# A second norm applied by ScalarE instead of VectorE, and its followers one unit later

## The chip, the cores and the metric

The kernel runs on one core of one Trainium2 chip. The metric is the device time of one execution in microseconds (us). The kernel before the change takes 211.42 us, the median of two runs (211.34 and 211.49). A core has five engines that work side by side, each through its own list of instructions and strictly in the order of that list: PE (TensorE, matmuls and transposes), DVE (VectorE), ACT (ScalarE), POOL (GpSimd) and SP (SyncE, which here only issues DMA transfers).

## The reference

`x` and `ctx` are 8 x 256 x 128 (batches, positions, channels). All matrices are float32. The program computes one block of a transformer:

```
ln(x)  = (x - mean) / sqrt(var + 1e-5)
x      = x + attention(ln(x), ctx, ctx)          # 16 heads of 8, causal, biases, output projection
h      = ln(x)                                   # the second norm
p      = softmax(h @ router_w.T)                 # 16 experts
gate   = the four largest p of each row, zero elsewhere
x      = x + sum over 2 shared experts of  gelu(h @ up) @ down
           + sum over 16 routed experts of gate * (gelu(h @ up) @ down)    # hidden width 64
```

The change concerns `h`, the second norm, and what is computed from it directly: its transpose, the router and the gates.

## The kernel before, in words

**Turns and units.** The five programs are written by hand, with semaphores between them. Each runs the same loop, `attention`: turns 0 to 12, and in each turn units 0 to 11. The eight batches of 256 rows go through it as through a pipeline. In turn i the batch i is projected to queries and keys, batch i-1 has the maxima of its scores taken (PE L968 and L971 into a bank, DVE L815 out of it), batch i-2 has its scores computed again with the maxima folded in (PE L988), exponentiated (ACT L626), masked by a select (POOL L462) and summed against the values (PE L1006, L1009), batch i-3 is divided by the sums and projected (step `o`, which adds the residual and ends with the statistics of the second norm, DVE L858, L863, L867), and batch i-4 is normed a second time, routed and gated.

**The second norm's chain.** Step `rstd2`: POOL adds the epsilon (L499) and raises to the power -1/2 (L501). Step `norm2`: DVE subtracts the mean and multiplies, one TENSOR_SCALAR for each of the two tiles of 128 rows (L827). Step `xn2`: PE transposes both (L1060), ACT copies the transpose to float32 (L648) and to the rounded high part `xh` (L649); `xl`: POOL takes the low part. `router`: PE L1067. `top`, `is_top`, `chosen`, `gate`: DVE takes the largest eight, marks the first four, and makes the gates (L762 to L784); `exp`: ACT L656. `g_parts`: POOL splits the gates in a high and a low part (L505, L507). `gates`: PE transposes them (L1099) and ACT copies them to `gate_t` (L668).

**What sets the order.** The table `steps` gives each step a lag in turns and a unit; `moved` overrides it for late batches; `due(name, turn, t)` asks whether a step falls in this unit. Within a unit the order is that of the code of the engine. A step that moves in the table moves on all engines that take part in it. The steps share two banks of PSUM (`users`), and PE waits for the reader of the former step before it writes a bank again.

**The end.** Turn 9 holds the last scores: two exps per unit instead of one, and no maxima. After it, up to turn 12, chunks of the feed-forward stand between the last steps (`early_units`): for 512 columns of rows, nine chunks k of 128 hidden units, each an up-projection (PE L910 to L912), a gelu (ACT L570, DVE's copy of the first one L709), for k > 0 the gates spread over the hidden units (PE L919) and multiplied in (DVE L712), a high part (ACT L576) and a low part (DVE L719) of the product, and the down-projection three chunks later (PE L927 to L930). ACT copies the nine chunks' finished sums out (L581) before PE may start the next ones. The first gates chunk needs batches 0 and 1 only. For batches 6 and 7, ScalarE is spared the router's exponential: POOL raises e to a power instead (L529). ACT L601 copies the sums of P times V out of PSUM. Buffers are used again: in the chunks, gelu and its products go by `sb_probs`, the finished sums by `sb_o_raw`. From turn 12 a loop on each engine does the remaining chunks.

## Time and profile before

| | before |
|---|---|
| time, median of 2 runs (lowest to highest) | 211.42 us (211.34 to 211.49) |
| time of the profiled execution | 212.61 us |
| its span, first to last instruction | 210.9 us |
| mean granted clock of TensorE | 0.987 |
| instructions | 5067 |
| PE busy, share of the span | 182.4 us, 86% |
| PEld (weight loads, beside PE) busy | 133.5 us, 63% |
| DVE busy | 168.0 us, 80% |
| ACT busy | 144.4 us, 68% |
| POOL busy | 112.3 us, 53% |
| chain of work that ended last: PE, DVE, queue of SP, issue | 59%, 12%, 11%, 7% |

The profiled execution is one run, a little longer than the median; the durations of the rows further down come from it. Busy shares are means over stages with different limits: the load of the first inputs, the steady turns, turn 9, and the feed-forward. The chain is followed back from the last instruction, each time to what released it. A row of a timeline gives the start, the duration, the engine and line, the operation with its tiles, and in brackets how long the engine had been idle before and what ended that.

### The profile page before, as it was taken

How to read it: one execution, taken by the hardware profiler on the slowest of the kernel's cores; microseconds unless marked ns; L12 is line 12 of the kernel's file. 1: busy time of each engine (PE TensorE's matmuls, PEld its weight loads, DVE VectorE, ACT ScalarE, POOL GpSimd, SP SyncE). 2: the span in 40 equal slices, each digit the busy share in tenths (PEclk: the TensorE clock that was granted, in tenths of full speed). 3: DMA queues.
4: the chain of work that ended last, by engine and by line, in shares of the span. 5: the costliest groups of instructions: out<-in, count | busy, mean ns of one | idle time of the engine just before them, and what ended most of it. 6: DMA issues, size and time to landing. Idle time of an engine off the chain costs nothing.

```text
span 210.9 us, 5067 instructions
## 1 busy us (share of the span) xinstructions
PE 182.4 (86%) x1546; PEld 133.5 (63%) x1546; DVE 168.0 (80%) x610; ACT 144.4 (68%) x277; POOL 112.3 (53%) x217
## 2 busy tenths in 40 slices
PE   0640796999799999999999999889999989999991
PEld 0320464666467777777777675466887867887870
DVE  5549799684778999999999997149989977778781
ACT  8373424687568878788788878877668658568651
POOL 8629851573845967759678776851593910000000
PEclk9999998899999999999999999999999999999998
DMA  3478413023233232332323210100000100010001
GB/s 74 105 210 273 112 41 92 13 75 83 60 87 95 73 102 70 81 100 65 105 73 82 78 34 3 36 2 26 8 0 0 37 15 0 3 50 0 29 21 50
DMA packets 23737, 12.99 MB, mean 62 GB/s; under 512 B 4696, under 2 KB 23400, under 8 KB 23712
## 3 DMA queue, kind: packets, MB, share of 16 engines
q1 hardware_dynamic: 23616, 12.65, 21.8%
q8 instruction: 12, 0.20, 0.4%
q14 instruction: 13, 0.11, 0.2%
q0 software_dynamic: 96, 0.03, 0.1%
HBM read 3.86 MB, written 1.05 MB: 23 GB/s over the span
## 4 chain that ended last, share of the span: by engine, by line
PE 59%; DVE 12%; SPq 11%; issue 7%; DMA 4%; ACT 3%; POOL 1%; DVEq 0%; ACTq 0%; POOLq 0%
SPq L372 6%; PE psum L1006 5%; PE psum L988 4%; PE psum L927 4%; PE psum L930 4%; PE psum L928 4%; PE psum L968 4%; DVE sb_masked L815 4%; PE psum L910 4%; PE psum L912 4%; PE psum L911 4%; PE psum L919 4%; DMA sb_x<-in_x 3%; PE psum L1009 2%; SPq L392 2%
## 5 line engine op out<-in xcount | busy, mean ns | idle before, releaser
L626 ACT ACTIVATE sb_probs<-psum 128x512 f32<-128x512 f32 x96 | 54.2, 603 | 10.4 <-PE psum L988 8.2
L462 POOL TENSOR_SCALAR_AFFINE_SELECT sb_probs<-sb_probs 128x256 f32<-128x256 f32 (+1 forms) x96 | 45.4, 491 | 18.6 <-ACT sb_probs L626 17.9
L815 DVE CUSTOM_DVE_ANT_0 sb_masked<-psum,sb_fut_w 128x256 bf16<-128x256 f32 x128 | 47.4, 417 | 3.5 <-PE psum L968 3.3
L968 PE MATMUL psum<-sb_qk_op 96*128 96x256 bf16 x128 | 26.1, 290 | 9.0 <-issue 6.4
L570 ACT ACTIVATE sb_probs<-psum 128x512 f32<-128x512 f32 x36 | 21.6, 600 | 15.8 <-PE psum L912 15.7
L712 DVE TENSOR_TENSOR sb_probs<-sb_probs,psum 128x512 f32<-128x512 f32 x32 | 21.9, 684 | 6.9 <-ACT sb_probs L570 6.9
L988 PE MATMUL psum<-sb_qk_op 128*128 128x256 bf16 x128 | 24.8, 277 | 1.4 <-ACT sb_probs L626 0.7
L821 DVE TENSOR_REDUCE sb_mx<-psum 128x4 f32<-128x512 f32 x32 | 21.6, 674 | 4.8 <-PE psum L974 4.6
L719 DVE TENSOR_TENSOR sb_hid_l<-sb_probs,sb_hid_h 128x512 fp32r<-128x512 f32 x36 | 24.7, 685 | 0.2
L576 ACT CAST sb_hid_h<-sb_probs 128x512 fp32r<-128x512 f32 x36 | 22.1, 614 | 2.0 <-DVE sb_probs L712 1.8
L1006 PE MATMUL psum<-sb_probs,sb_v_op 128*32 128x256 f32 x256 | 20.5, 391 | 1.2 <-ACT sb_o_raw L601 0.8
L968 PEld LDWEIGHTS psum<-sb_qk_op 96*128 96x128 bf16 x128 | 11.7, 105 | 13.1 <-issue 7.2
L910 PE MATMUL psum<-sb_xh,sb_up_h 128*128 128x512 f32 (+1 forms) x36 | 15.5, 431 | 0.0
L988 PEld LDWEIGHTS psum<-sb_qk_op 128*128 128x128 bf16 x128 | 11.3, 98 | 5.9 <-DMA sb_qk_op<-sb_m_t 2.1
L927 PE MATMUL psum<-sb_hid_h,sb_dn_h 128*128 128x512 f32 x36 | 14.6, 405 | 0.0
L930 PE MATMUL psum<-sb_hid_l,sb_dn_h 128*128 128x512 f32 x36 | 14.4, 401 | 0.0
L928 PE MATMUL psum<-sb_hid_h,sb_dn_l 128*128 128x512 f32 x36 | 14.3, 396 | 0.0
L912 PE MATMUL psum<-sb_xh,sb_up_l 128*128 128x512 f32 (+1 forms) x36 | 14.2, 396 | 0.0
L911 PE MATMUL psum<-sb_xl,sb_up_h 128*128 128x512 f32 (+1 forms) x36 | 14.2, 395 | 0.0
L974 PEld LDWEIGHTS psum<-sb_qk_op 96*128 96x128 bf16 x128 | 10.5, 102 | 5.6 <-issue 1.1
L1031 PE MATMUL psum<-sb_ctx,sb_wk 128*128 128x256 f32 x16 | 7.0, 530 | 8.0 <-DMA sb_ctx<-in_ctx_t 6.6
L971 PE MATMUL psum<-sb_fut_w,sb_id_b 128*128 128x512 bf16 x32 | 13.0, 405 | 1.0 <-DVE sb_mx L821 1.0
(116 smaller groups left out, 413.9 us busy)
## 6 DMA issues: line engine op xcount, KB each, us to landing
sb_qk_op<-sb_qk SPq DMA_DIRECT2D x96, 64.0 KB
sb_ctx<-in_ctx_t SPq DMA_DIRECT2D x8, 128.0 KB, 2.4
sb_num<-sb_o_raw SPq DMA_DIRECT2D x8, 128.0 KB, 2.1
out<-sb_o_raw SPq DMA_DIRECT2D x4, 256.0 KB, 2.3
sb_x<-in_x SPq DMA_DIRECT2D x3, 256.0 KB, 5.7
sb_probs<-in_rup_t SPq DMA_DIRECT2D x1, 512.0 KB, 5.8
sb_probs<-in_rdown SPq DMA_DIRECT2D x1, 512.0 KB, 6.2
sb_x<-in_x SPq DMA_DIRECT2D x2, 128.0 KB, 2.4
```

Of the source, the lines that this page charges most:

```text
L462: nc.gpsimd.affine_select(out=v, in_=v, compare_op=ALU.is_ge, fill=0.0, base=0, pattern=[[0, v.shape[1]], [1, P]], channel_multiplier=-1). ...
L626: nc.scalar.activation(probs[g][:, u * BANK:(u + 1) * BANK], psum[:, BANK_S + n % SB, :], ACT.Exp, scale=float(DH) ** -0.5).then_inc(s_exp, 1)
L719: nc.vector.tensor_tensor(hid_l[buf[k]][:, :], hid[buf[k]], hid_h[buf[k]][:, :].bitcast(F32), ALU.subtract).then_inc(hid_lo, 1)
L815: nc.vector.tensor_tensor_reduce(masked[:, 2 * (t % 4) + n, :], psum[:, BANK_M + t % MB, S * n:S * n + S], fut_w[:, :], -1.0, 3.0e38, ALU. ...
L910: mm(psum[:, k % UP_BANKS, :], up_h[:, w], xh[:, cols], start=True, stop=False)
L911: mm(psum[:, k % UP_BANKS, :], up_h[:, w], xl[:, cols], start=False, stop=False)
L927: mm(psum[:, 5, :], dn_h[:, w], hid_h[buf[k]][:, :], start=(k == 0), stop=False)
L928: mm(psum[:, 5, :], dn_l[:, w], hid_h[buf[k]][:, :], start=False, stop=False)
L930: mm(psum[:, 5, :], dn_h[:, w], hid_l[buf[k]][:, :], start=False, stop=(k == NCH - 1)).then_inc(d_ps, 1)
L968: last = mm(v[:, n, :], q_op[side][0:MROW0, h, P:2 * P], k_op[side][0:MROW0, h, :], start=True, stop=True)
L988: last = mm(bank[:, S * n:S * n + S], k_op[side][:, h, 0:P], q_op[side][:, h, :], start=True, stop=True)
L1006: mm(bank[32 * j:32 * j + 32, col:col + S], v_op[side][:, 0, J * g + j, :], probs[g][:, S * j:S * j + S], start=True, stop=False)
```

## The change

The application of the second norm moves from DVE to ACT. DVE computed (x - mean) * rs; ACT now computes rs * x + shift in one ACTIVATE for each tile of 128 rows, with rs as its scale and shift as its bias, both read from tiles with one value per row. POOL makes the shift, -mean * rs, by two more small operations behind the power. DVE's bn_stats of the next batch now wait for POOL's last shift, and POOL's power waits for ACT's norm of the batch before. In the table, `norm2` and the steps from `xn2` to `gates` fall one unit later (`gates` from unit 11 to unit 0 of the next turn). Of the overrides only batch 5's `gate`, `g_parts` and `gates` change: by two units, and from the end of turn 9 to unit 1 of turn 10. Against before, the lines of PE are 6 higher in the changed kernel, those of ACT 6 up to the new norm and 14 behind it, those of DVE 14 up to its former norm and 6 behind it.

```diff
@@ -159,6 +159,7 @@
         mv2 = sb("mv2", [P, QB, 2], F32)
         var2 = sb("var2", [P, QB], F32)
         rs2 = sb("rs2", [P, QB], F32)
+        nmr2 = sb("nmr2", [P, QB], F32)
         xn2 = sb("xn2", [P, QB, E], F32)
         xn2_t = sb("xn2_t", [E, S], F32)
         xh = sb("xh", [E, T], F32R)
@@ -211,7 +212,7 @@
         pv_ps, pv_read = sem("pv_ps"), sem("pv_read")
         num_in, den_in, rden_in = sem("num_in"), sem("den_in"), sem("rden_in")
         den_inv, rden_ps, att_done, o_ps, x2_done = sem("den_inv"), sem("rden_ps"), sem("att_done"), sem("o_ps"), sem("x2_done")
-        stats2, rstd2, xn2_done = sem("stats2"), sem("rstd2"), sem("xn2_done")
+        stats2, rstd2, shift2, xn2_done = sem("stats2"), sem("rstd2"), sem("shift2"), sem("xn2_done")
         xn2t_ps, xn2t_read, xh_done, xl_done = sem("xn2t_ps"), sem("xn2t_read"), sem("xh_done"), sem("xl_done")
         r_ps, r_exp, r_step = sem("r_ps"), sem("r_exp"), sem("r_step")
         g_step, g_last, g_zero, pads_set, spr_zero, hrow_zero = (sem("g_step"), sem("g_last"), sem("g_zero"), sem("pads_set"),
@@ -295,9 +296,9 @@
 
 
         steps = {
-            "max1": (2, 1), "qk": (0, QK_TICK), "recip": (3, 4), "rstd2": (4, 0), "norm2": (4, 1), "xn2": (4, 3), "router": (4, 5),
-            "top": (4, 6), "xl": (4, 6), "exp": (4, 7), "is_top": (4, 7), "max0": (1, 8), "chosen": (4, 8), "v": (1, 9),
-            "rden": (3, 9), "gate": (4, 9), "g_parts": (4, 10), "o": (3, 11), "gates": (4, 11),
+            "max1": (2, 1), "qk": (0, QK_TICK), "recip": (3, 4), "rstd2": (4, 0), "norm2": (4, 2), "xn2": (4, 4), "router": (4, 6),
+            "top": (4, 7), "xl": (4, 7), "exp": (4, 8), "is_top": (4, 8), "max0": (1, 8), "chosen": (4, 9), "v": (1, 9),
+            "rden": (3, 9), "gate": (4, 10), "g_parts": (4, 11), "o": (3, 11), "gates": (5, 0),
         }
 
 
@@ -305,7 +306,7 @@
         moved = {
             ("qk", 1): (0, UNITS - 1),
             ("max1", 7): (9, 0),
-            ("gate", 5): (9, 8), ("g_parts", 5): (9, 9),
+            ("gate", 5): (9, 10), ("g_parts", 5): (9, 11), ("gates", 5): (10, 1),
             ("rden", 6): (9, 8), ("o", 6): (9, 9), ("rstd2", 6): (10, 0), ("norm2", 6): (10, 1), ("xn2", 6): (10, 3),
             ("router", 6): (10, 5), ("top", 6): (10, 6), ("xl", 6): (10, 4), ("exp", 6): (10, 7), ("is_top", 6): (10, 7),
             ("chosen", 6): (11, 2), ("gate", 6): (11, 2), ("g_parts", 6): (11, 3), ("gates", 6): (11, 8),
@@ -498,7 +499,12 @@
                         pool.wait_ge(stats2, count(4 * c + 4))
                         nc.gpsimd.tensor_scalar(var2[:, :], mv2[:, :, 1], 1e-5, None, ALU.add).then_inc(rstd2, 1)
                         pool.wait_ge(rstd2, count(2 * c + 1))
+                        pool.wait_ge(xn2_done, QB * c)
                         nc.gpsimd.tensor_tensor(rs2[:, :], var2[:, :], halfs[:, 0:QB], ALU.pow).then_inc(rstd2, 1)
+                        nc.gpsimd.tensor_scalar(nmr2[:, :], mv2[:, :, 0], -1.0, None, ALU.mult).then_inc(shift2, 1)
+                        pool.wait_ge(shift2, 2 * c + 1)
+                        pool.wait_ge(rstd2, 2 * c + 2)
+                        nc.gpsimd.tensor_tensor(nmr2[:, :], nmr2[:, :], rs2[:, :], ALU.mult).then_inc(shift2, 1)
                     c = due("g_parts", turn, t)
                     if c is not None:
                         pool.wait_ge(r_step, count(RSTEPS * (c + 1)))
@@ -639,6 +645,14 @@
                     if t == QK_TICK + 2 and c is not None and c >= 2:
                         act.wait_ge(qk_less, 2 * c + 2)
                         nc.scalar.copy(qk2[turn.side(0)][:, 1:5:3, :], qk_res[:, :, :]).then_inc(qk_mid, 1)
+                    c = due("norm2", turn, t)
+                    if c is not None:
+                        act.wait_ge(xn2t_ps, c)
+                        act.wait_ge(x2_done, c + 1)
+                        act.wait_ge(shift2, 2 * c + 2)
+                        for a in range(QB):
+                            nc.scalar.activation(xn2[:, a, :], x2[:, c * QB + a, :], ACT.Identity, bias=nmr2[:, a:a + 1],
+                                                 scale=rs2[:, a:a + 1]).then_inc(xn2_done, 1)
                     c = due("xn2", turn, t)
                     if c is not None:
                         act.wait_ge(xl_done, c)
@@ -819,14 +833,6 @@
                             src = psum[:, BANK_M + t % MB, :].rearrange("p (j k) -> p j k", j=J)
                             dst = mx[turn.side(1)][:, 0, J * g:J * g + J]
                             nc.vector.tensor_reduce(dst, src, AX, ALU.max, negate=True).then_inc(m_max, 1)
-                    c = due("norm2", turn, t)
-                    if c is not None:
-                        dve.wait_ge(xn2t_ps, c)
-                        dve.wait_ge(rstd2, count(2 * c + 2))
-                        for a in range(QB):
-                            nc.vector.tensor_scalar(xn2[:, a, :], x2[:, bass.ds(c * QB + a, 1), :].rearrange("p a e -> p (a e)"),
-                                                    mv2[:, a, 0:1], rs2[:, a:a + 1], ALU.subtract, ALU.mult)\
-                                .then_inc(xn2_done, 1)
                     if isinstance(turn.at, int) and (turn.at, t) == (0, 9):
                         dve.wait_ge(c_in, 16 * 9)
                         nc.vector.tensor_copy(bv_all[:, :], bv_sb[:, :].to_broadcast([P, P])).then_inc(bv_spread, 1)
@@ -858,7 +864,7 @@
                         nc.vector.tensor_tensor(rows, psum[:, BANK_B, 0:QB * P].rearrange("p (a e) -> p a e", a=QB), rows,
                                                 ALU.add).then_inc(x2_done, 1)
                         dve.wait_ge(x2_done, count(c + 1))
-                        dve.wait_ge(rstd2, count(2 * c))
+                        dve.wait_ge(shift2, 2 * c)
                         for a in range(QB):
                             nc.vector.bn_stats(st2[:, a, :], x2[:, bass.ds(c * QB + a, 1), :].rearrange("p a e -> p (a e)"))\
                                 .then_inc(stats2, 1)
```

ScalarE in turn 4, from the projection's bias onward, batch 0's norm being the first one. `sb_probs` are the scores' exps, `sb_xn_t` and `sb_xh` the copies of the transposed norm. Before:

```order
L617 ACTIVATE sb_qk<-psum,sb_bk 128x256
L626 ACTIVATE sb_probs<-psum 128x512 x2
L641 CAST sb_qk<-sb_qk_res 128x2x256
L648 COPY sb_xn_t<-psum 128x256
L649 CAST sb_xh<-psum 128x256
```

and with the change:

```order
L623 ACTIVATE sb_qk<-psum,sb_bk 128x256
L632 ACTIVATE sb_probs<-psum 128x512
L654 ACTIVATE sb_xn<-sb_x,sb_nmr,sb_rs 128x128 x2
L632 ACTIVATE sb_probs<-psum 128x512
L647 CAST sb_qk<-sb_qk_res 128x2x256
L632 ACTIVATE sb_probs<-psum 128x512
L662 COPY sb_xn_t<-psum 128x256
L663 CAST sb_xh<-psum 128x256
```

The two ACTIVATEs of the norm stand between the exps of units 2 and 3; the copies of the transpose come behind one more exp. On PE the transposes (L1060, now L1066) accordingly stand behind unit 4's maxima and scores instead of unit 3's.

VectorE at the end of turn 9, from the choice of batch 5's experts to the first product with the gates (`sb_probs<-sb_probs,psum`). Before:

```order
L775 TENSOR_REDUCE sb_chosen<-sb_is_top 128x32
L777 TENSOR_REDUCE sb_exs<-sb_ex 128x2
L780 RECIPROCAL sb_rexs<-sb_exs 128x2
L781 TENSOR_TENSOR sb_gsel<-sb_ex,sb_chosen 128x32
L784 TENSOR_TENSOR sb_gate<-sb_gsel,sb_rexs 128x32
L852 TENSOR_TENSOR sb_att<-psum,sb_num 128x256
L709 COPY sb_probs<-sb_probs 128x512
L858 TENSOR_TENSOR sb_x<-psum,sb_x 128x256
L863 BN_STATS sb_st<-sb_x 128x6 x2
L867 BN_AGGR sb_mv<-sb_st 128x2 x2
L712 TENSOR_TENSOR sb_probs<-sb_probs,psum 128x512
```

and with the change:

```order
L858 TENSOR_TENSOR sb_att<-psum,sb_num 128x256
L723 COPY sb_probs<-sb_probs 128x512
L789 TENSOR_REDUCE sb_chosen<-sb_is_top 128x32
L791 TENSOR_REDUCE sb_exs<-sb_ex 128x2
L864 TENSOR_TENSOR sb_x<-psum,sb_x 128x256
L869 BN_STATS sb_st<-sb_x 128x6 x2
L873 BN_AGGR sb_mv<-sb_st 128x2 x2
L794 RECIPROCAL sb_rexs<-sb_exs 128x2
L795 TENSOR_TENSOR sb_gsel<-sb_ex,sb_chosen 128x32
L798 TENSOR_TENSOR sb_gate<-sb_gsel,sb_rexs 128x32
L726 TENSOR_TENSOR sb_probs<-sb_probs,psum 128x512
```

Choice and gate of batch 5 stood ahead of the division by the sums (`sb_att`) of batch 6; now they stand behind the copy of the first gelu, and the gate behind batch 6's statistics. On PE the transposes of batch 5's gates (L1099, now L1105) stay between the second and third chunk, and the router's matmuls (L1067, now L1073) stand between the last two sums of turn 9, where they stood ahead of both.

ScalarE at the border of turns 9 and 10, from the table of the gelu onward. Before:

```order
L570 ACT_TABLE_LOAD
L570 ACTIVATE sb_probs<-psum 128x512 x2
L576 CAST sb_hid_h<-sb_probs 128x512
L668 CAST sb_gate_t<-psum 128x256
L570 ACTIVATE sb_probs<-psum 128x512
```

and with the change:

```order
L576 ACT_TABLE_LOAD
L576 ACTIVATE sb_probs<-psum 128x512 x2
L582 CAST sb_hid_h<-sb_probs 128x512
L654 ACTIVATE sb_xn<-sb_x,sb_nmr,sb_rs 128x128 x2
L682 CAST sb_gate_t<-psum 128x256
L576 ACTIVATE sb_probs<-psum 128x512
```

Batch 6's norm now stands ahead of the copy of batch 5's gates and of the third gelu.

## Rows read from the trace of the kernel before

**Rows 1.** Windows, turn 7: us; PE, PEld, DVE, ACT, POOL busy; clock, DMA.

```profile
104.17:117.39 13.22, 13.22 (x159) 9.97 (x159) 13.05 (x61) 10.97 (x25) 10.13 (x23) 1.00 0.30 79
```

**Rows 2.** Timeline of PE in turn 7: start, us, instruction, idle before.

```profile
106.97 0.38 PE L1060 MATMUL psum<-sb_id_f,sb_xn 128*128 128x128 f32 x2
107.18 0.39 PE L968 MATMUL psum<-sb_qk_op 96*128 96x256 bf16 x2
107.44 0.39 PE L988 MATMUL psum<-sb_qk_op 128*128 128x256 bf16 x2
107.67 0.38 PE L971 MATMUL psum<-sb_fut_w,sb_id_b 128*128 128x512 bf16 x1
```

**Rows 3.** Timeline of ACT in turn 7.

```profile
106.43 0.47 ACT L617 ACTIVATE sb_qk<-psum,sb_bk 128x256 bf16<-128x256 f32 x1
106.79 1.08 ACT L626 ACTIVATE sb_probs<-psum 128x512 f32<-128x512 f32 x2
```

**Rows 4.** Groups by line: busy us, mean ns, idle before.

```profile
L617 ACT ACTIVATE sb_qk<-psum,sb_bk 128x256 bf16<-128x256 f32 x8 | 3.7, 467 | 0.0
L648 ACT COPY sb_xn_t<-psum 128x256 f32<-128x256 f32 x8 | 2.9, 368 | 0.7 <-PE psum L1060 0.7
L656 ACT ACTIVATE sb_ex<-sb_lgm 128x32 f32<-128x32 f32 x6 | 1.4, 230 | 1.2 <-DVE sb_lgm L766 1.2
```

**Rows 5.** Timeline of PE in turn 8.

```profile
119.79 0.44 PE L1060 MATMUL psum<-sb_id_f,sb_xn 128*128 128x128 f32 x2 [0.33 <-DVE sb_xn L827]
```

**Rows 6.** Timeline of ACT and PE in turn 9.

```profile
135.28 0.37 ACT L648 COPY sb_xn_t<-psum 128x256 f32<-128x256 f32 x1 [0.54 <-PE psum L1060]
137.20 0.57 PE L1067 MATMUL psum<-sb_rw,sb_xn_t 128*128 128x16 f32 x4
138.62 0.64 PE L1006 MATMUL psum<-sb_probs,sb_v_op 128*32 128x256 f32 x8 [0.85 <-ACT sb_o_raw L601]
```

**Rows 7.** Timeline of DVE, POOL, PE, end of turn 9.

```profile
138.88 0.29 DVE L775 TENSOR_REDUCE sb_chosen<-sb_is_top 128x32 f32<-128x128 f32 x1
139.58 0.19 DVE L784 TENSOR_TENSOR sb_gate<-sb_gsel,sb_rexs 128x32 f32<-128x32 f32 x1
144.14 0.69 DVE L712 TENSOR_TENSOR sb_probs<-sb_probs,psum 128x512 f32<-128x512 f32 x1
140.13 0.25 POOL L507 TENSOR_TENSOR sb_g_parts<-sb_gate,sb_g_parts 128x32 fp32r<-128x32 f32 x1
142.82 0.38 PE L1099 MATMUL psum<-sb_id_f,sb_g_parts 128*128 128x128 f32 x2
144.88 0.50 PE L919 MATMUL psum<-sb_gate_t,sb_spr 128*128 128x512 f32 x1
147.08 0.39 PE L919 MATMUL psum<-sb_gate_t,sb_spr 128*128 128x512 f32 x1
```

**Rows 8.** Timeline of POOL, DVE, ACT, PE in turn 11.

```profile
157.21 0.71 POOL L501 TENSOR_TENSOR sb_rs<-sb_var,sb_halfs 128x2 f32<-128x2 f32 x1
158.03 0.60 DVE L827 TENSOR_SCALAR sb_xn<-sb_x,sb_mv,sb_rs 128x128 f32<-128x128 f32 x2 [0.99 <-POOL sb_rs L501]
156.89 0.60 ACT L570 ACTIVATE sb_probs<-psum 128x512 f32<-128x512 f32 x1 [0.67 <-PE psum L912]
161.53 0.58 ACT L581 COPY sb_o_raw<-psum 128x512 f32<-128x512 f32 x1
162.16 0.51 PE L927 MATMUL psum<-sb_hid_h,sb_dn_h 128*128 128x512 f32 x1
```

**Rows 9.** Timeline of PE, then windows as in rows 1: turns 1 and 9.

```profile
33.01 0.39 PE L968 MATMUL psum<-sb_qk_op 96*128 96x256 bf16 x2 [1.47 <-DVE sb_mx L815]
34.00:36.00 2.00, 1.72 (x13) 0.97 (x10) 2.00 (x10) 1.05 (x2) 0.32 (x2) 0.72 0.37 98
36.00:38.00 2.00, 2.00 (x7) 1.46 (x7) 0.90 (x6) 0.85 (x3) 0.91 (x3) 0.50 0.27 74
131.08:140.41 9.33, 7.55 (x112) 4.69 (x111) 2.90 (x16) 7.13 (x16) 7.72 (x17) 1.00 0.08 20
```

## The prediction, made before the changed kernel ran

> **What bounds the kernel now.** I read the granted clock first, then the windows of the turns, then the chain of waits, then the timelines of the places that the change touches. In the windows a full turn (turn 7) lasts 13.22 us, and PE is busy for all of them at a clock of 1.00; DVE is busy for 13.05 us, ACT for 10.97, POOL for 10.13 [rows 1]. Two engines are nearly full, so busy shares don't say which one sets the turn. The starts of PE do: they follow one another at the pace of the data, 0.21 to 0.23 us for 512 columns, and the one irregular step, 0.26 us before L988 at 107.44, is a wait for an exp of ScalarE [rows 2]. PE has no hole that a lighter DVE could fill, so PE sets the turn, and whatever makes PE wait is added to it. From turn 9 on there are three more places where PE's order meets a late engine: ScalarE's copy of the sums (PE waited 0.85 us) [rows 6], the first chunks of the feed-forward [rows 7], and the last batch's norm [rows 8].
>
> **What goes.** DVE loses two TENSOR_SCALAR for each of eight batches, 0.60 us for a pair at 158.03 [rows 8]. Where PE doesn't wait for DVE, that is worth nothing. The one wait of PE for them in the turns is 0.33 us in turn 8 [rows 5], taken up below.
>
> **The ACTIVATE that comes instead** has no row: 128 columns, bias and scale both read from tiles. 256 columns with one such operand take 0.467 us, a copy of 256 columns without one 0.368, 32 columns without one 0.230 [rows 4]. So an operand costs about 0.10; between 0.230 and 0.368 half-way is 0.3, and two operands make 0.5. I take 0.47, the nearest row; the ends are 0.23 and 0.60, the last by L570 [rows 8]. The next one starts 0.36 us later, as after L617 at 106.43 [rows 3].
>
> **Turns 4 to 7, the norm of batches 0 to 3.** ScalarE gets the two right behind the exp of unit 2, ahead of the exp of unit 3. That pair of exps took 1.08 us from 106.79 [rows 3], so the second place begins about 107.30. The two end at 107.30 + 0.36 + 0.47 = 108.13, and PE can transpose from about 108.2. PE comes there sooner: its transposes (L1060) change place with unit 4's maxima (L968), 0.21 each, unit 4's scores (L988) still wait for the exp of unit 2 until 107.44, and the transposes stand at 107.67, where L971 stood [rows 2]. PE waits to 108.2, and L971 starts at 108.41 instead of 107.67: 0.74 us. The exp of unit 3 is over by then. Four turns: **+2.9 us**; with 0.23 us (and 0.13 between) it is 0.25 a turn, 1.0 in all, with 0.60 about 0.9 a turn, 3.6.
>
> **Turn 8** has no projection ahead of the exps, so the ScalarE chain is shorter; it takes the place of the 0.33 us wait for DVE [rows 5]. **0**, with ends -0.3 and +0.4.
>
> **GpSimd** gets two small operations per batch, 0.25 us each by L507 [rows 7]. They follow the power that was there, and ScalarE asks for their result 1 us or more later; behind them in the queue are the selects, whose readers stand units away, and POOL is idle for 3.1 us of the turn [rows 1]. **0**; if all of it came through to PE at the start of four turns, 4 x 0.5 = 2.0. The router, the choice of experts and the gates of batches 0 to 4 move with their producers by the same unit, so each wait keeps its distance: 0. The new waits on earlier batches (POOL for the last norm, DVE for the last shift) ask for events of a turn before: 0. There is no DMA in the change, so SP's queue keeps its order.
>
> **Turn 9** is ScalarE's: PE waits for its copy at 138.62, and ScalarE's one hole ahead of that is 0.54 us [rows 6]. The two ACTIVATEs take 0.72 us of issue there; between 0.2 and 0.7 comes through, I take 0.5. The router's matmuls (0.57 us [rows 6], overlapping the next by some 0.2) now stand between the last two sums, ahead of the copy on which the first gelu waits: 0.4. The small exp (0.23 [rows 4], overlapped by 0.1) now stands ahead of the table load: 0.1. **+1.0**, ends 0.3 and 1.4.
>
> **Batch 5's gates, end of turn 9.** This is the step that is easy to miss. DVE did the five small operations of chosen and gate at 138.88 to 139.77, in idle time; now chosen comes behind the first gated chunk and gate behind batch 6's statistics, just ahead of L712, which started at 144.14 [rows 7]. The five end 0.89 later, at 145.03; POOL's two copies, 0.25 each like L507 with a step between, make it 145.6. PE transposes the gates at the same place between the second and third chunk as before, 142.82 [rows 7]: it now waits until 145.7, 2.9 us. PE started L919 at 144.88 on L712's end at 144.83 [rows 7], a wait of an estimated 0.2 that goes. Behind it on POOL come the five operations of batch 6's norm (0.25, 0.25, 0.25, 0.25 and the power's 0.71 [rows 7, 8]; four of 0.25 with the steps between about 1.0), so the shift is there about 147.3. ScalarE stands at its two ACTIVATEs until then, with a copy and the third gelu queued behind: 147.3 + 0.83 + 0.3 + 0.6 = 149.0, DVE's product 0.69 more [rows 7]. PE, 2.7 us late, asks for it at 147.08 + 2.7 = 149.8: just hidden. **+2.7**, ends 2.3 and 3.3.
>
> **Batch 7's norm, turn 11.** Its power ends at 157.92, late because POOL's long exp precedes it; DVE waited 0.99 us for it [rows 8]. With two small operations more ScalarE starts at 158.5 and is free at 159.25. Queued behind: the gelu that began at 156.89, and up to the copy of the finished sums (L581) six operations of 512 columns (0.54 each by the pair [rows 3]) and two of 256 (0.37 [rows 4]), less overlaps 3.9 us. L581 would start at 159.25 + 3.9 = 163.1 instead of 161.53 and end 0.58 later; PE asks for it before its next chain at 162.16 [rows 8]. **+1.5**; ends 0.5 (ScalarE catches up) and 2.3.
>
> **Sum:** 2.9 + 0 + 0 + 1.0 + 2.7 + 1.5 = +8.1 us. The profiled execution, of whose span of 210.9 us I argue, took 212.61; the median of the runs is 211.42. On the median: **219.5 us**, a span of 219.0. All low ends: 1.0 - 0.3 + 0.3 + 2.3 + 0.5 = 3.8.
>
> **Rivals.**
> *The clock falls too.* In turn 1 PE waited 1.47 us at 33.01, and the clock was 0.72 from 34 to 36 and 0.50 from 36 to 38, which is 1.2 of 2.4 GHz [rows 9]. The new wait for batch 5's gates is twice as long; against it, the waits of turn 9, up to 0.85 [rows 6], left the clock at 1.00 [rows 9]. Those two rows lost 2 x 0.28 + 2 x 0.50 = 1.6 us of full speed: 219.5 + 1.6 = 221.1. In the Trainium skill, "TensorE: Matmul & The Clock Gate" (Part 1, What's actually happening) says that the throttled state is the default and activity releases it; by that rule the wait costs twice and the sum is 221.1; with a clock like that of turn 9 it costs once and the sum stays 219.5.
>
> *The waits are absorbed.* Short ACTIVATEs, and a ScalarE that catches up: all low ends, 211.4 + 3.8 = 215.2. For it: the price has no row. Against: 2.3 of it come from DVE's order alone.
>
> *DVE sets the turn after all.* Its 13.05 of 13.22 [rows 1] would speak for it, if PE's waits were hidden in its modelled ends. Then each of turns 4 to 8 is shorter by two TENSOR_SCALAR, 5 x 0.60 = 3.0 us, the ScalarE waits of those turns vanish in it, and the rest stays: 211.4 - 3.0 + 1.0 + 2.7 + 1.5 = 213.6, no change that can be told. It decides if PE can start the pieces of a turn 0.6 us sooner; the even steps of 0.21 to 0.23 [rows 2] speak against.
>
> **Numbers.** The forecast 0.50, the clock 0.27, absorbed 0.13, DVE 0.10. About 2% is what a measurement of this kernel tells from no change: below 207.2 faster, above 215.65 slower. DVE and most of the absorbed case give same, 0.18; faster 0.02; slower 0.80. The range leaves out the DVE case and reaches over the absorbed one and the clock: 214.5 to 222.5. The forecast's own range is 217.5 to 221.
>
> **What will show it.** In the changed kernel's turns 4 to 7, PE should wait about 0.5 us for the new ACTIVATE ahead of the transposes, and the turns last near 14.0 us; the ACTIVATE itself should read 0.45 to 0.5 us. At batch 5's gates PE should wait close to 3 us for POOL, with DVE's gate behind its statistics. The PE wait ahead of the second down chain should trace to ScalarE's copy. If turns 4 to 7 stay at 13.3 us, the ScalarE step is wrong; if they shrink, DVE was the bound; if the gates' transposes don't wait, the largest step is wrong.

## The result and the profile after

The changed kernel took 223.76 us (223.46 and 224.07), against 211.42 us before: a ratio of 1.0584, 95% interval 1.052 to 1.0648. The forecast was 219.5 us, with a range to 222.5. The direction was right, and the time lies 1.3 us above the range (223.76 against 222.5).

Two executions are few for this kernel. Four more of the changed kernel gave 220.43 to 223.43 us (median 221.12, inside the range), and eleven of the kernel before, beside the last experiments, 211.07 to 212.99 (median 212.08). The profiled execution took 224.07 us, its span is 222.2 us: 11.3 longer than the profiled one of before. A start that differs by over 1 us from one execution to the next is in these numbers, and it is a part of the answer. Of two kernels below, the one with filled waits and the one whose last norms VectorE applies, the profiled execution was in a slower state, over 1.5% above the shortest of its kernel, so times and ratios leave it out, and only stage lengths are read from its trace.

**Turns 4 to 7.** Their length is counted between the first sums of the turns. Windows of turn 7, columns as in [rows 1]:

```profile
107.49:121.55 14.06, 13.61 (x160) 9.83 (x158) 12.52 (x60) 11.66 (x27) 10.54 (x25) 1.00 0.28 74
```

It lasts 14.06 us and PE is idle in it for 0.45; before, counted in the same way, turn 7 lasts 13.29 (the window of [rows 1], 13.22, is cut a little short). The timeline of PE in that turn, to be read beside [rows 2]:

```profile
110.36 0.38 PE L974 MATMUL psum<-sb_qk_op 96*128 96x256 bf16 x2
110.83 0.39 PE L994 MATMUL psum<-sb_qk_op 128*128 128x256 bf16 x2
111.59 0.44 PE L1066 MATMUL psum<-sb_id_f,sb_xn 128*128 128x128 f32 x2 [0.36 <-ACT sb_xn L654]
111.86 0.38 PE L977 MATMUL psum<-sb_fut_w,sb_id_b 128*128 128x512 bf16 x1
```

The scores of unit 4 (L994) start 0.47 us behind the maxima ahead of them, where one piece takes 0.22; then the transposes wait 0.36 for the norm and start 0.76 behind. ScalarE in the same stretch, beside [rows 3]:

```profile
110.18 0.60 ACT L632 ACTIVATE sb_probs<-psum 128x512 f32<-128x512 f32 x1
110.66 0.88 ACT L654 ACTIVATE sb_xn<-sb_x,sb_nmr,sb_rs 128x128 f32<-128x128 f32 x2
111.43 0.60 ACT L632 ACTIVATE sb_probs<-psum 128x512 f32<-128x512 f32 x1
```

The exp of unit 2 ends at 110.78, and the scores start at 110.83. The pair of ACTIVATEs ends at 111.54, and the transposes start at 111.59. One ACTIVATE measures 0.494 us, the median of its 16; 0.47 was taken. In the Trainium skill, "ScalarE: Activation LUTs" (What ACT_TABLE_LOAD costs) gives a fixed price, one per column and one for each operand read from a tile; an estimate by them is 0.48, and the trace agrees with its 0.494.

**The end of turn 9.** PE's timeline, beside [rows 6, 7], and then VectorE's last operation of batch 5's gate and GpSimd's second copy:

```profile
143.56 0.64 PE L1012 MATMUL psum<-sb_probs,sb_v_op 128*32 128x256 f32 x8 [1.91 <-ACT sb_o_raw L607]
146.64 0.99 PE L916 MATMUL psum<-sb_xh,sb_up_h 128*128 128x512 f32 x1
152.00 0.54 PE L1105 MATMUL psum<-sb_id_f,sb_g_parts 128*128 128x128 f32 x2 [1.96 <-issue]
```

```profile
151.10 0.19 DVE L798 TENSOR_TENSOR sb_gate<-sb_gsel,sb_rexs 128x32 f32<-128x32 f32 x1
151.65 0.25 POOL L513 TENSOR_TENSOR sb_g_parts<-sb_gate,sb_g_parts 128x32 fp32r<-128x32 f32 x1
```

PE waits 1.91 us for ScalarE's copy where it waited 0.85, and 1.96 us for the gates where it waited for nothing. The gate is done at 151.29 and GpSimd's copy at 151.90, 5.26 us behind the first up-projection; the prediction had put the copy at 145.6, 5.2 behind that of before. PE comes late to it because its clock had fallen after the first wait:

```profile
146.00:147.00 1.00, 1.00 (x7) 0.82 (x4) 0.03 (x1) 0.89 (x3) 0.00 (x0) 0.50 0.00 0
151.00:152.00 1.00, 0.00 (x0) 0.03 (x1) 0.97 (x4) 0.00 (x0) 0.47 (x3) 1.00 0.00 0
153.00:154.00 1.00, 1.00 (x3) 0.76 (x3) 0.00 (x0) 0.00 (x0) 0.82 (x3) 0.50 0.00 0
```

In these windows (us; PE, PEld, DVE, ACT, POOL busy; clock, DMA) the clock is at 0.50, that is 1.2 GHz, at 146, back at 1.00 in the second wait, and at 0.50 again behind it. From 144 to 156 us it fell twice.

**Batch 7's norm**, beside [rows 8]: GpSimd, ScalarE, PE.

```profile
160.72 5.45 POOL L535 TENSOR_TENSOR sb_ex<-sb_e_base,sb_lgm 128x32 f32<-128x32 f32 x1 [1.88 <-DVE sb_lgm L780]
168.20 0.19 POOL L507 TENSOR_TENSOR sb_nmr<-sb_nmr,sb_rs 128x2 f32<-128x2 f32 x1
168.51 0.88 ACT L654 ACTIVATE sb_xn<-sb_x,sb_nmr,sb_rs 128x128 f32<-128x128 f32 x2 [2.10 <-POOL sb_nmr L507]
173.07 0.58 ACT L587 COPY sb_o_raw<-psum 128x512 f32<-128x512 f32 x1
169.44 0.44 PE L1066 MATMUL psum<-sb_id_f,sb_xn 128*128 128x128 f32 x2 [0.22 <-ACT sb_xn L654]
173.70 0.50 PE L933 MATMUL psum<-sb_hid_h,sb_dn_h 128*128 128x512 f32 x1 [0.35 <-ACT sb_o_raw L587]
```

GpSimd's exponential of batch 6 ends at 166.17, its shift for batch 7 at 168.39; ScalarE norms until 169.39, copies the finished sums at 173.07, and PE's tenth down chain, the first for the next columns, waits for that. This is the chain that the prediction described.

**The start**, which the prediction had not touched. VectorE's group of four TENSOR_SCALAR, GpSimd's first long subtraction, and PE's wait in turn 1, beside [rows 9]:

```profile
19.93 5.68 DVE L764 TENSOR_SCALAR sb_xn<-sb_x,sb_mv,sb_rs 128x128 f32<-128x128 f32 x4
22.91 2.62 POOL L453 TENSOR_TENSOR sb_up_l<-sb_probs,sb_up_h 128x1152 fp32r<-128x1152 f32 x1
34.21 0.39 PE L974 MATMUL psum<-sb_qk_op 96*128 96x256 bf16 x2 [3.08 <-DVE sb_mx L829]
```

The four take 5.68 us and end with the subtraction, at 25.6 (one of them alone takes 4.06 us, the median is 0.34). PE waits 3.08 us for maxima where it waited 1.47. The order of these instructions is the same in both kernels, and turn 4 begins at 65.32 instead of 64.07.

### The profile page after: what moved, and what is told of

The parts are those of the page before. It is cut to its first block, busy times and chain, and to the rows that moved or that the text cites. A ratio compares the mean times of both kernels' runs of the same rounds, so it can differ in the third digit from the quotient of the medians.

```text
span 222.2 us, 5099 instructions
## 1 busy us (share of the span) xinstructions
PE 185.3 (83%) x1546; PEld 133.5 (60%) x1546; DVE 166.4 (75%) x594; ACT 149.1 (67%) x293; POOL 115.4 (52%) x233
## 4 chain that ended last, share of the span: by engine, by line
PE 48%; DVE 12%; ACT 10%; SPq 10%; issue 9%; POOL 5%; DMA 4%; ACTq 0%; DVEq 0%; POOLq 0%
SPq L373 6%; PE psum L1012 5%; PE psum L974 3%; PE psum L994 3%; PE psum L933 3%; PE psum L936 3%; ACT sb_probs L632 3%; PE psum L934 3%; PE psum L917 3%; PE psum L918 3%; PE psum L916 3%; ACT sb_xn L654 2%; DMA sb_x<-in_x 2%; PE psum L925 2%; DVE sb_xn L764 2%
## 5 line engine op out<-in xcount | busy, mean ns | idle before, releaser
L632 ACT ACTIVATE sb_probs<-psum 128x512 f32<-128x512 f32 x96 | 56.7, 607 | 14.2 <-PE psum L994 12.3
L829 DVE CUSTOM_DVE_ANT_0 sb_masked<-psum,sb_fut_w 128x256 bf16<-128x256 f32 x128 | 48.9, 479 | 3.5 <-PE psum L974 3.0
L974 PE MATMUL psum<-sb_qk_op 96*128 96x256 bf16 x128 | 25.8, 288 | 11.4 <-issue 5.9
L576 ACT ACTIVATE sb_probs<-psum 128x512 f32<-128x512 f32 x36 | 21.5, 599 | 16.5 <-PE psum L918 16.5
L994 PE MATMUL psum<-sb_qk_op 128*128 128x256 bf16 x128 | 24.8, 277 | 1.9 <-ACT sb_probs L632 0.7
L974 PEld LDWEIGHTS psum<-sb_qk_op 96*128 96x128 bf16 x128 | 11.2, 104 | 16.3 <-issue 7.8
L916 PE MATMUL psum<-sb_xh,sb_up_h 128*128 128x512 f32 (+1 forms) x36 | 16.3, 453 | 0.0
L994 PEld LDWEIGHTS psum<-sb_qk_op 128*128 128x128 bf16 x128 | 11.4, 98 | 6.9 <-ACT sb_probs L632 3.2
L917 PE MATMUL psum<-sb_xl,sb_up_h 128*128 128x512 f32 (+1 forms) x36 | 15.0, 416 | 0.0
L918 PE MATMUL psum<-sb_xh,sb_up_l 128*128 128x512 f32 (+1 forms) x36 | 14.9, 414 | 0.0
L764 DVE TENSOR_SCALAR sb_xn<-sb_x,sb_mv,sb_rs 128x128 f32<-128x128 f32 x16 | 12.9, 982 | 2.5 <-POOL sb_rs L450 2.5
```

What stands on the lines that cost most here:

```text
L632: nc.scalar.activation(probs[g][:, u * BANK:(u + 1) * BANK], psum[:, BANK_S + n % SB, :], ACT.Exp, scale=float(DH) ** -0.5).then_inc(s_exp, 1)
L829: nc.vector.tensor_tensor_reduce(masked[:, 2 * (t % 4) + n, :], psum[:, BANK_M + t % MB, S * n:S * n + S], fut_w[:, :], -1.0, 3.0e38, ALU. ...
L916: mm(psum[:, k % UP_BANKS, :], up_h[:, w], xh[:, cols], start=True, stop=False)
L917: mm(psum[:, k % UP_BANKS, :], up_h[:, w], xl[:, cols], start=False, stop=False)
L974: last = mm(v[:, n, :], q_op[side][0:MROW0, h, P:2 * P], k_op[side][0:MROW0, h, :], start=True, stop=True)
L994: last = mm(bank[:, S * n:S * n + S], k_op[side][:, h, 0:P], q_op[side][:, h, :], start=True, stop=True)
```

## The experiments

All stage lengths below come from the traces. Turn 4 to 7 lengths are between first sums; "the end" is from the first sum of turn 9 to the start of PE's last group of transposes: 75.48 us before, 82.56 with the change.

**The gates of batch 5, alone.** In the kernel before, only the table entries of batch 5's gate are those of the change:

```diff
-            ("gate", 5): (9, 8), ("g_parts", 5): (9, 9),
+            ("gate", 5): (9, 10), ("g_parts", 5): (9, 11), ("gates", 5): (10, 1),
```

> The kernel before, with the three small operations of batch 5's gate on VectorE behind batch 6's statistics (its followers on GpSimd and PE keep their order). Theory: PE waits about 2.5 us at the gates' transposes and the clock falls behind it as in the changed kernel: 211.4 + 2.5 + 1.3 = 215.2 us; 213.9 without a fall of the clock. Rival (the order of those operations is hidden by something that is late anyway): 211.4 us.

214.75 us against 212.22, ratio 1.0101 (1.0043 to 1.0159). PE and the windows behind it:

```profile
145.44 0.41 PE L1099 MATMUL psum<-sb_id_f,sb_g_parts 128*128 128x128 f32 x2 [2.30 <-issue]
146.00:148.00 2.00, 2.00 (x10) 1.61 (x9) 1.06 (x4) 1.67 (x4) 0.74 (x2) 1.00 0.00 0
```

The wait is there, 2.30 us, and the end is 1.79 us longer: part of the wait is given back where PE had waited for VectorE anyway. But the clock stayed at 1.00 behind a longer wait than that of the change. So the order of VectorE's operations costs about 2 us by itself, and the clock does not fall behind every wait of this length.

**Batch 5 back at its old units, in the changed kernel:**

```diff
-            ("gate", 5): (9, 10), ("g_parts", 5): (9, 11), ("gates", 5): (10, 1),
+            ("norm2", 5): (9, 1), ("xn2", 5): (9, 3), ("router", 5): (9, 5), ("top", 5): (9, 6), ("xl", 5): (9, 6),
+            ("exp", 5): (9, 7), ("is_top", 5): (9, 7), ("chosen", 5): (9, 8), ("gate", 5): (9, 8), ("g_parts", 5): (9, 9),
+            ("gates", 5): (9, 11),
```

> The changed kernel, with batch 5's steps from the norm to the gates back in the units they had before (ScalarE still norms). Theory (the two long waits of PE at the end of turn 9 cost themselves and a fall of the clock behind each): the wait for the gates' transposes (1.96 us) goes and with it the second fall, together 2.5 + 1.3 = 3.8; the router stands ahead of both last sums again, 0.4 of turn 9. 223.8 - 4.2 = 219.6 us; 218.6 if the wait for ScalarE's copy, then about 1.5 us, no longer lets the clock fall. Rival (the clock would fall at this point anyway): only the waits go, 2.5 + 0.4, and 220.9 us.

219.09 us (ratio to before 1.0303, 1.0246 to 1.0359). The end is 79.08 us, 3.5 less than with the change. PE:

```profile
147.92 0.38 PE L1107 MATMUL psum<-sb_id_f,sb_g_parts 128*128 128x128 f32 x2
152.07 0.44 PE L1068 MATMUL psum<-sb_id_f,sb_xn 128*128 128x128 f32 x2 [0.89 <-ACT sb_xn L656]
```

The gates' transposes no longer wait, and the clock is at 1.00 from 130 to 158 us. What remains shows in the second row: PE waits 0.89 us for batch 6's norm, which the prediction had called just hidden. Behind it PE waits once more for the same ScalarE, and from the first down chain to the fourth it loses 1.4 us in all.

**PE kept busy in the two waits, in the changed kernel.** Matmuls of 512 columns into a bank that nobody reads, 7 ahead of the sum that waits for ScalarE's copy and 9 ahead of the gates:

```diff
+            def fill(n):
+                for _ in range(n):
+                    mm(psum[:, BANK_M + 2, :].rearrange("p (j k) -> p j k", j=J), id_b[:, :],
+                       fut[:, :].unsqueeze(1).to_broadcast([P, J, P]), start=True, stop=True)
...
+                    if (turn.at, t) == (9, 6):
+                        pe.wait_ge(m_max, maxima_done(NB, 0))
+                        fill(7)
...
+                        if c == 5:
+                            pe.wait_ge(m_max, maxima_done(NB, 0))
+                            fill(9)
```

> The changed kernel, with matmuls without use on PE: 7 of 512 columns ahead of the wait for ScalarE's copy in turn 9 and 9 ahead of the gates of batch 5. They take only time in which PE waits. Theory (the idle stretch lets the clock fall): the clock stays at 1.00 from turn 9 to the fourth chunk and the time falls by about 2.3 us, to 221.5 us; the gates' transposes still stand at some 5 us behind the first up-projection. Rival (the clock falls for another reason, or its fall is hidden in the waits): 223.8 us, within 0.4.

221.62 us (219.19 to 222.40, without the profiled execution of 223.51), ratio 1.0406 (1.0319 to 1.0494): the runs scatter too much to tell 1 us, so the stage is read. PE's timeline:

```profile
141.87 1.67 PE L1021 MATMUL psum<-sb_fut_w,sb_id_b 128*128 128x512 bf16 x7
143.95 0.64 PE L1012 MATMUL psum<-sb_probs,sb_v_op 128*32 128x256 f32 x8 [0.40 <-ACT sb_o_raw L607]
148.82 2.12 PE L1021 MATMUL psum<-sb_fut_w,sb_id_b 128*128 128x512 bf16 x9
151.67 0.44 PE L1116 MATMUL psum<-sb_id_f,sb_g_parts 128*128 128x128 f32 x2 [0.73 <-POOL sb_g_parts L513]
```

The fillers take 1.67 and 2.12 us of the waits, the clock is 1.00 in every window from 130 to 158 us, and the first down chain starts 18.05 us behind turn 9's first sum, where the change has 20.29. That is 2.2 us, close to the 2.3 expected. At the end only 0.85 of it is left (81.71 against 82.56): with a full clock PE comes sooner to batch 6's and batch 7's norms and waits there. In the Trainium skill, "TensorE: Matmul & The Clock Gate" (Part 1, What's actually happening) takes the throttled state as the default, released by activity; the traces agree in so far as the two with filled waits, this one and a later one, show 1.00 from 130 to 158 us.

**The norms of batches 6 and 7 on VectorE, in the changed kernel:**

```diff
-                    if c is not None:
+                    if c is not None and c < NB - 2:
                         act.wait_ge(xn2t_ps, c)
...
+                    if c is not None and c >= NB - 2:
+                        dve.wait_ge(xn2t_ps, c)
+                        dve.wait_ge(rstd2, count(2 * c + 2))
...
```

> The changed kernel, with the norms of batches 6 and 7 on VectorE as before, and without their shifts on GpSimd. Theory: behind the gates PE loses nothing more. The 1.3 us at batch 7's norm go (from the transposes to the second down chain), and up to 0.7 us that batch 6's norm hides behind the fall of the clock: the stretch from turn 9 on is 80.6 to 81.3 us instead of 82.6, the time 1.3 to 2 us less. Rival (ScalarE is late there for its gelus, not for the norm): no gain.

217.79 us (217.63 to 220.15, without the profiled execution of 220.93; ratio 1.0307, 1.0236 to 1.0378). The end is 80.73 us, 1.8 less, with a long fall of the clock in it (0.50 from 144 to 148 us). At the eighth down chain PE stands 0.34 us nearer to before than with the change, at the tenth 1.75: the 1.4 between them is batch 7's term, predicted at 1.5.

**The turns, taken apart.** Four kernels. The first moves the transposes of batches 0 to 4 one more unit, so that PE asks for the norm later:

```diff
-            "max1": (2, 1), "qk": (0, QK_TICK), "recip": (3, 4), "rstd2": (4, 0), "norm2": (4, 2), "xn2": (4, 4), "router": (4, 6),
-            "top": (4, 7), "xl": (4, 7), "exp": (4, 8), "is_top": (4, 8), "max0": (1, 8), "chosen": (4, 9), "v": (1, 9),
+            "max1": (2, 1), "qk": (0, QK_TICK), "recip": (3, 4), "rstd2": (4, 0), "norm2": (4, 2), "xn2": (4, 5), "router": (4, 7),
+            "top": (4, 8), "xl": (4, 8), "exp": (4, 9), "is_top": (4, 9), "max0": (1, 8), "chosen": (4, 10), "v": (1, 9),
...
```

> The changed kernel, with the transposes of the norms of batches 0 to 4 and their followers one more unit later (batch 5 as in the changed kernel). Theory (a turn is PE's work, and PE waits for the two ACTIVATEs): PE finds the norm done, turns 4 to 7 last about 13.3 us instead of 14.06, and the time falls by 4 x 0.77 = 3.1 to 220.7 us. Rival (ScalarE's 0.88 us of new work makes the turn longer wherever PE asks for it): turns of 14.06 us and 223.8 us.

Missed: 223.05 us (ratio 1.0487, 1.0433 to 1.0541), and turns of 14.31 us, longer still. PE and ScalarE:

```profile
98.17 0.40 PE L1000 MATMUL psum<-sb_qk_op 128*128 128x128 bf16 x4 [0.41 <-ACT sb_probs L634]
99.29 0.44 PE L1068 MATMUL psum<-sb_id_f,sb_xn 128*128 128x128 f32 x2
96.75 0.88 ACT L656 ACTIVATE sb_xn<-sb_x,sb_nmr,sb_rs 128x128 f32<-128x128 f32 x2
97.52 0.60 ACT L634 ACTIVATE sb_probs<-psum 128x512 f32<-128x512 f32 x1
```

The transposes find their norm, but now the scores of unit 5 wait 0.41 us for the exp that stands behind the two ACTIVATEs. PE has two banks for scores, so ScalarE's 0.77 us between two exps reach it a piece later. The wait was not where PE asks for the norm, it was ScalarE's place in the chain of exps.

The second has the table of the change but VectorE norms; the third has ScalarE's norm and the table of before. Their edits are whole parts of the change, `steps` and `moved` in the one, all the rest in the other:

```diff
-            ("gate", 5): (9, 8), ("g_parts", 5): (9, 9),
+            ("gate", 5): (9, 10), ("g_parts", 5): (9, 11), ("gates", 5): (10, 1),
...
```

> The kernel before with the table of the changed kernel: VectorE norms, and the steps from the norm to the gates are one unit later, batch 5's as in the change. Theory: turns 4 to 7 stay at 13.3 us; from turn 9 on 0.4 us for the router and 1.8 to 2.5 us for batch 5's gates, some 0.9 more if the clock falls: 212.2 + 2.2 to 3.8 = 214.4 to 216.0 us. Rival (the shift costs in each turn too, through PE's transposes or the banks): turns of 13.6 us and more, over 217 us.

> The changed kernel with the table of before: ScalarE norms with GpSimd's shift, but the norm stands in unit 1 and its followers where they were. The shift alone cost 0.61 us per turn (13.91 against 13.30), both together 0.76. Theory (one chain of exps, scores and transposes, in which any piece that moves out of a wait or into the chain costs): ScalarE waits in unit 1 for GpSimd's shift until about 1.7 us behind the turn's first sum, 0.5 us later than its first projection ACTIVATE stood, so turns of 13.7 to 13.9 us; from turn 9 on only batches 6 and 7 and the start of turn 9 cost, 3 to 4 us: 217 to 218.5 us. Rival (the shift in the table was the whole cost in the turns): 13.3 us, and 215 to 216.5 us.

Shift alone: 217.92 us (ratio 1.0288, 1.0246 to 1.0329), turns of 13.91. ScalarE alone: 219.07 us (ratio 1.0322, 1.0290 to 1.0354), turns of 14.05. Before 13.33 (13.29 in three turns of four), both together 14.06. So the parts do not add: either one brings most of the loss, and undoing either one in the changed kernel brings back 0.15 or nothing. Both expectations were off; for the shift it was the rival that came, a cost in each turn. PE in the kernel with the shift alone, then in the one with ScalarE alone:

```profile
93.96 0.38 PE L968 MATMUL psum<-sb_qk_op 96*128 96x256 bf16 x2
94.43 0.39 PE L988 MATMUL psum<-sb_qk_op 128*128 128x256 bf16 x2
94.75 0.44 PE L1060 MATMUL psum<-sb_id_f,sb_xn 128*128 128x128 f32 x2
95.03 0.38 PE L971 MATMUL psum<-sb_fut_w,sb_id_b 128*128 128x512 bf16 x1
```

```profile
95.40 0.38 PE L994 MATMUL psum<-sb_qk_op 128*128 128x256 bf16 x2
96.37 0.44 PE L1066 MATMUL psum<-sb_id_f,sb_xn 128*128 128x128 f32 x2 [0.58 <-ACT sb_xn L654]
```

With the shift alone, the scores wait 0.25 us for the exp of unit 2 and the transposes 0.1 for VectorE: before, the transposes stood ahead of those scores and filled that wait [rows 2]. The rest of the 0.6, some 0.25 us, stands ahead of two later scores, one of them where the gates' transposes had stood. With ScalarE alone the transposes keep their place and wait 0.58 us for the norm.

The fourth put the norm of batches 0 to 3 where ScalarE waited for scores, at unit 11, and its followers into units 1 to 8 of the next turn:

```diff
+            **{("norm2", b): (b + 4, 11) for b in range(4)}, **{("xn2", b): (b + 5, 1) for b in range(4)},
+            **{("router", b): (b + 5, 3) for b in range(4)}, **{("top", b): (b + 5, 4) for b in range(4)},
...
+            **{("gates", b): (b + 5, 8) for b in range(4)},
```

> The changed kernel, with the norm of batches 0 to 3 at unit 11 on ScalarE, where it waited 0.95 us for scores, and its followers in units 1 to 8 of the next turn. The run before showed that PE, when its transposes stand later, waits for the exp behind the norm instead. Theory (ScalarE's 0.77 us between two exps, on which scores wait in turn, are the cost; in a hole they cost nothing): turns 4 to 7 last 13.3 us and the time falls by 3 us. Rival (the operation costs wherever it stands, since the exps of a turn and PE's scores form one chain): turns of 14.0 us and no gain.

228.69 us (ratio 1.0775, 1.0724 to 1.0826), turns of 15.69. It does not answer its question. PE and ScalarE:

```profile
97.12 0.59 PE L1079 MATMUL psum<-sb_rw,sb_xn_t 128*128 128x16 f32 x4 [1.00 <-DVE sb_qk_res L814]
103.06 0.41 PE L1111 MATMUL psum<-sb_id_f,sb_g_parts 128*128 128x128 f32 x2 [0.66 <-issue]
107.00 0.87 ACT L660 ACTIVATE sb_xn<-sb_x,sb_nmr,sb_rs 128x128 f32<-128x128 f32 x2
```

The norm itself is harmless at 107.00: from the output projection to the next first sum PE takes 1.66 us, before 1.85 with the gates' transposes (0.22) among it. But the router now shares its bank with the projection and waits 1.00 us for VectorE's read of it, and the gates wait 0.66. These two places cost more than the hole gave.

**The start.** The changed kernel once more:

> The changed kernel once more, without an edit. Theory (the first 40 us vary from execution to execution by over 1 us in every kernel): the profiled starts of turn 4 differ from 65.32 us by up to about 1 us, while turns 4 to 7 last 14.06 us again and the rest 82.6 us from turn 9 on, less where the clock falls only once. Rival (the change itself lengthens the start): turn 4 starts at 65.0 to 65.7 us as in all kernels so far in which ScalarE norms, against 64.1 and 64.4.

221.12 us (220.43 to 223.43), ratio 1.0418 (1.0367 to 1.0470); turn 4 begins at 64.68, turns 4 to 7 last 14.07, the end 82.50 with two falls of the clock. Over the eleven traces up to here turn 4 began between 63.26 and 65.72 us: between 63.26 and 64.44 in the three in which VectorE norms, between 63.89 and 65.72 in the eight in which ScalarE does. The ranges overlap, and the start varies without the change too; eleven traces are too few to show that the change has no part in it.

One thing that varies is the meeting of VectorE and GpSimd. The long TENSOR_SCALAR of the first group took 4.04 us or more in eight of the eleven traces, among them the one with the gates of batch 5 alone, where VectorE norms; in three, among them this second one of the changed kernel, no operation stood that long. A second group met the other subtraction in all eleven. In the kernel before, GpSimd now waits ahead of each of its two long subtractions:

```diff
                     pool.wait_ge(w_hi, 1)
+                    pool.wait_ge(xn_done, X_PARTS[2][1])
                     lo_part(up_l, up_f, up_h).then_inc(w_lo, 1)
...
                     pool.wait_ge(w_hi, 2)
+                    pool.wait_ge(xn_done, X_PARTS[-1][1])
                     lo_part(dn_l, dn_f, dn_h).then_inc(w_lo, 1)
```

> The kernel before, with two waits on GpSimd: its two long subtractions of weights in turns 0 and 1 (2.62 us each) start only when VectorE has applied the first norm to rows 512 to 1023 and to the last rows. In the trace of before a group of four TENSOR_SCALAR on VectorE that began within 0.1 us of the second subtraction took 3.39 us, where the same group took 1.11 three us earlier. Theory (the two hold each other up, and VectorE sets that stretch): the group takes 1.1 us and turn 4 starts up to 2.3 us sooner, 211.9 - 1.0 to 2.3 = 209.6 to 210.9 us, with less spread. Rival (the stretch is set by transfers of the operands): 211.9 us within 0.5.

208.63 us against 212.08, ratio 0.9841 (0.9807 to 0.9876): 1.6% less than the kernel before, and more than expected. VectorE, GpSimd, and a window:

```profile
28.79 1.11 DVE L752 TENSOR_SCALAR sb_xn<-sb_x,sb_mv,sb_rs 128x128 f32<-128x128 f32 x4
30.05 2.62 POOL L452 TENSOR_TENSOR sb_dn_l<-sb_probs,sb_dn_h 128x1152 fp32r<-128x1152 f32 x1 [1.29 <-DVE sb_xn L752]
36.00:38.00 2.00, 1.91 (x30) 1.19 (x28) 2.00 (x10) 1.86 (x5) 1.58 (x3) 1.00 0.08 21
```

The group takes 1.11 us, the subtraction starts behind it, turn 4 begins at 60.18 and the clock stays at 1.00 where [rows 9] show 0.72 and 0.50. Before, group and subtraction met:

```profile
28.87 3.39 DVE L750 TENSOR_SCALAR sb_xn<-sb_x,sb_mv,sb_rs 128x128 f32<-128x128 f32 x4
28.80 2.62 POOL L452 TENSOR_TENSOR sb_dn_l<-sb_probs,sb_dn_h 128x1152 fp32r<-128x1152 f32 x1
```

The difference of 2.3 us and the 1.6 us that [rows 9] lost to the slow clock make 3.9 us, and turn 4 begins as much sooner than in the profiled execution of before (64.07).

The same two waits were then put into the changed kernel, without and with the fillers:

> The changed kernel with the same two waits on GpSimd in turns 0 and 1, so that its start no longer varies. Kernel w1 (before with these waits) took 208.6 us. Theory (the change costs 3.05 us in turns 4 to 8 and 7.1 us from turn 9 on with the two falls of the clock, 6.2 us without them): 208.6 + 9.3 to 10.2 = 217.9 to 218.8 us, and the clock falls behind the two waits at the end of turn 9 as before. Rival (part of the 12.3 us first measured belongs to the change at the start): 220 us and more.

> The same, with the matmuls without use ahead of the two long waits of PE. Theory: the clock stays at 1.00 from 20 us to the end, the time is 217.9 us with little spread, 0.9 us less than with the falls. Rival (the falls of the clock are hidden wholly by later waits): the same time as without the matmuls.

218.61 us (217.88 to 219.79) and 217.74 us (217.41 to 219.15), 10.0 and 9.1 us above 208.63, with turn 4 at 60.69 and 60.27: both times as expected, though the intervals of their ratios (1.0279 to 1.0364, 1.0240 to 1.0322) overlap. The falls of the clock that were expected did not come in the profiled execution of the first one: it has the clock at 1.00 from end to end, behind these waits of PE:

```profile
138.98 0.64 PE L1014 MATMUL psum<-sb_probs,sb_v_op 128*32 128x256 f32 x8 [1.91 <-ACT sb_o_raw L609]
146.76 0.41 PE L1107 MATMUL psum<-sb_id_f,sb_g_parts 128*128 128x128 f32 x2 [2.75 <-issue]
146.00:150.00 4.00, 3.17 (x16) 2.37 (x16) 1.51 (x4) 1.14 (x4) 2.21 (x6) 1.00 0.04 6
```

2.75 us for the gates (2.9 was predicted), and no fall. This execution took 218.67 us, no less than the median of its kernel, so the 0.9 us between the two medians is not shown to be the price of the clock. The end shows it: 81.73 us here without a fall and without fillers, 81.71 in the first kernel with fillers, 82.56 and 82.50 in the two traces of the changed kernel, which have two falls each.

Behind the gates comes batch 6's norm: GpSimd's first operation, ScalarE's two ACTIVATEs, VectorE's next product with the gates, and PE, which waits for that product:

```profile
146.74 0.59 POOL L500 TENSOR_SCALAR sb_var<-sb_mv 128x2 f32<-128x2 f32 x1
148.86 0.88 ACT L656 ACTIVATE sb_xn<-sb_x,sb_nmr,sb_rs 128x128 f32<-128x128 f32 x2 [3.88 <-POOL sb_nmr L507]
150.53 0.69 DVE L728 TENSOR_TENSOR sb_probs<-sb_probs,psum 128x512 f32<-128x512 f32 x1 [3.01 <-ACT sb_probs L578]
151.27 0.50 PE L927 MATMUL psum<-sb_gate_t,sb_spr 128*128 128x512 f32 x1 [0.34 <-DVE sb_probs L728]
```

The shift is ready at 148.75, 2.1 us behind GpSimd's copy of the gates; the prediction had reckoned with 1.7 (145.6 to 147.3). VectorE's product ends at 151.22, and PE starts L927 0.73 us behind the last part of the up-projection ahead of it, where before it took 0.23.

So this trace shows the change without a fall of the clock, turns 4 to 8 counted against the kernel before with the same two waits, the rest against the kernel before: 2.91 us in turns 4 to 7, 0.17 in turn 8, 1.33 in turn 9, 2.61 up to the first down chain, 0.78 at batch 6's norm and 1.55 to the end: 9.35 us.

## Why the prediction missed, point by point

Two steps failed. The sum put batch 6's norm at nothing, and it cost 0.78 us; and it left the fall of the clock to a rival, where it cost 0.8 us in the profiled execution. Beside them the sum had no term for the start, 1.25 us in the profiled executions.

- **What bounds the kernel: right.** PE sets the turn; taking 0.6 us from VectorE gave nothing, its busy time in turn 7 went from 13.05 to 12.52 us and the turn grew.
- **Turns 4 to 7: right in size** (+2.9 predicted, +2.91 measured), and by the rows named. One reason behind it was too narrow: the step treats the wait as that of the transposes for the norm. The kernel with later transposes shows that it is ScalarE's place among the exps, and the one with the shift alone that moving the transposes costs most of it without ScalarE. By the step's own times the shift alone would cost 0.21 us a turn (L971 at 107.88 instead of 107.67), and it costs 0.6; that the whole came out right is partly luck.
- **Turn 8: right** within its ends, 0.17 us for 0. **GpSimd** costs nothing that shows in the turns, but its chain makes batch 6's norm late.
- **Turn 9: short by 0.3.** The 1.0 was 1.33 at a full clock, inside its ends.
- **Batch 5's gates: right**, 2.6 for 2.7, and in its mechanism.
- **Batch 6's norm: the term that failed.** "Just hidden" rested on 149.7 against 149.8, with no cost in either case. PE lost 0.8 us there with a full clock, and 1.4 with batch 5 back, 0.89 of it at the transposes; in the kernel with the shift alone, where VectorE norms and the clock is at 1.00 too, it lost nothing there. GpSimd's first operation took 0.59 us instead of 0.25 and ScalarE started late; a margin of 0.1 at the end of a chain of ten durations is no ground for a cost of nothing.
- **Batch 7's norm: right**, 1.55 for 1.5.
- **The sum** was therefore 8.1 where the trace at a full clock shows 9.35.
- **The clock: the choice that failed.** It was a rival with 0.27 and 221.1 us. In the profiled execution it fell twice, once behind the gates as the rival had it and once behind turn 9's wait, which it had not. Its price in the end was 0.8 us, not 1.6, since later waits took up the rest; in two traces of other kernels with the same wait of 1.91 us it did not fall. That four later executions have a median of 221.12, the rival's 221.1, is chance: its 1.6 us for the clock measured 0.8, and batch 6's norm and the start are not in it. The row of the wait of 0.85 us that left the clock alone spoke for the old wait, not for one of 1.9.
- **The start: not in the sum.** Turn 4 began 1.25 us later than in the profiled execution of before, which itself stood 1.2 us above the median. The 1.2 was put aside as a property of that run; it was a sign that one execution differs from the next by so much, and the range could have been wider by it.
- **The other rivals did not come:** the waits were not absorbed, and VectorE does not set the turn.

Sum over the profiled executions: 9.35 + 0.8 (clock) + 1.25 (start) = 11.4, and 11.3 us were measured. The medians differ by 12.3, 4.2 more than the 8.1 of the forecast: 1.25 in the terms, 0.8 for the clock, 1.25 at the start, and 0.9 because the profiled execution stands 1.2 above its median before the change and 0.3 with it.

## What to carry to other kernels

A full engine whose pieces follow evenly may still be held in place by three chains at once; then a piece that moves costs wherever a wait was hidden under it, and two such moves do not add up. So look for what the moved instruction covers at its old place, not only for what it waits for at the new one. And where the profiled execution stands off the median by more than a term of the sum, find the stage that varies before predicting: here a wait for order on an idle engine, GpSimd, shortened it and gained 3.5 us in the kernel before, more than any term of the sum.
